# Runge-Kutta recurrence beside attention: the residual sum x1 moved from VectorE to ScalarE and GpSimd, and waits that are always met added to two instruction streams

### What is the reference?

```python
def rk4_step(q, p, drive, coupling, bias):      # DT = 0.01, four derivatives
    # derivative: i = tanh(q) @ coupling.T
    #   dq = q - q**3/3 - p + drive + i + bias;  dp = 0.08*(q + 0.7 - 0.8*p)
    q_next = clip(q + DT/6*(dq1 + 2*dq2 + 2*dq3 + dq4), -20, 20)
    p_next = clip(p + DT/6*(dp1 + 2*dp2 + 2*dp3 + dp4), -20, 20)

def reference(x, cond, ...):                    # x: (128, 64, 512), cond: (128, 512)
    # L0: 64 steps, each needs the one before; q of every step is kept
    x = x + scan(rk4_step, q0=cond, p0=cond, drive=x[:, t])
    # L1: RMS norm with scale and shift from cond, qkv = xn @ W_qkv, 16 heads,
    # RMS norm of q and k, softmax attention over the 64 steps, o + o @ W_out
    return x + L1(x, cond, W_emb, W_qkv, W_out, ...)
```

### What was edited?

In the tiles 1 to 6 VectorE makes no x1. The last stage of a step writes its raw sum to `q_raw` (two tiles of 8 steps, ordered by chunk, step and batch row) in place of `stage_out[3]`. For each two steps ScalarE scales q into `q_kept`, and GpSimd clips it and adds x, with 128x128 elements each; this stands in the slots 9, 17 and 25 of the tile and 2 of the next. In GpSimd's and ScalarE's streams it stands ahead of the rest of those slots' background of the tiles. The last addition to `qk_row` goes from slot 34 behind a tile to 35. The input x is laid out by tile, chunk, step and row, in DRAM and in SBUF. The tables `DVE_LINE_UP` and `ACT_LINE_UP` put 1 to 3 additional waits into a stage of VectorE or ScalarE, on a semaphore that has long been reached; the instructions behind them come that many places later in the stream. In ScalarE's stream they stand at a stage's end, in VectorE's ahead of `tanh_change`.

```diff
+        q_raw = [sb(f"q_raw{k}", [P, C, TT, B]) for k in range(2)]
+        q_kept = sb("q_kept", [P, C, 2 * B])
...
+        DVE_LINE_UP = [(17, 20), (41, 41), (50, 51), (56, 61), (71, 72), (121, 124), (134, 134), (155, 156), (166, 166), (173, 176), (196, 197), (208, 208)]
+        ACT_LINE_UP = [(1, 3), (34, 35), (51, 51), (64, 72), (72, 72), (74, 84), (87, 92), (132, 135), (147, 148), (155, 157), (174, 180), (187, 189), (206, 212), (219, 221), (232, 244), (240, 244), (247, 253)]
+        def line_up(eng, table, n):
+            for first, last in table:
+                if first <= n <= last:
+                    eng.wait_ge(ones_ready, 1)
...
-            return q_first if n == 0 else stage_out[(n - 1) % STAGES]
+            return by_chunk(q_first[:, :]) if n == 0 else stage_out_of(n - 1)
+        def stage_out_of(n):
+            t, s = divmod(n, STAGES)
+            return q_raw[t // TT % 2][:, :, t % TT, :] if s == STAGES - 1 else by_chunk(stage_out[s][:, :])
+        def x1_on_pool(tile):
+            return 0 < tile < LAST
+        def steps_of(a, k):
+            return a[:, :, k:k + X1_STEPS, :].rearrange("p c t b -> p c (t b)")
...
-        QK_ADD_AT, V_ADD_AT = [22, 22, 33, 34], [49, 50]
+        QK_ADD_AT, V_ADD_AT = [22, 22, 33, 35], [49, 50]
+        X1_STEPS, X1_AT = 2, [9 - SLOTS, 17 - SLOTS, 25 - SLOTS, 2]
...
# ScalarE, in background(slot) ahead of `for tile, i in at(slot)`
+                for tile, i in ((tile, slot - SLOTS * (tile + 1)) for tile in range(LAST) if x1_on_pool(tile)):
+                    if i in X1_AT:
+                        scale_q(tile, X1_AT.index(i) * X1_STEPS)
+            def scale_q(tile, k):
+                if k or tile > 1:
+                    act.wait_ge(x1_ready, TT * tile + k)
+                act.activation(q_kept[:, :, :], steps_of(q_raw[tile % 2], k), ACT.Copy, scale=to_q[0]).then_inc(q_scaled, 1)
...
# VectorE
-                add = dve.tensor_tensor(stage_out[n % STAGES][:, half], ps_couple[h], known[n % 2][:, half], ALU.add)
+                add = dve.tensor_tensor(stage_out_of(n)[:, pair(h), :], by_chunk(ps_couple[h]), by_chunk(known[n % 2][:, half]), ALU.add)
...
                 find_own(n)
-                if t:
+                if t and not x1_on_pool((t - 1) // TT):
                     add_x1(t - 1)
                 find_known(n)
...
# GpSimd, in background(slot) ahead of `for tile, i in at(slot)`
+                for tile, i in ((tile, slot - SLOTS * (tile + 1)) for tile in range(LAST) if x1_on_pool(tile)):
+                    if i in X1_AT:
+                        add_x1(tile, X1_AT.index(i) * X1_STEPS)
+            def add_x1(tile, k):
+                t = TT * tile + k
+                if k == 0 and tile >= 2:
+                    pool.wait_ge(x1_turned, tile - 1)
+                    pool.wait_ge(xg_ready, C * (tile - 1))
+                if k == 0:
+                    x_wait(pool, t)
+                pool.wait_ge(q_scaled, len(X1_AT) * (tile - 1) + k // X1_STEPS + 1)
+                pool.tensor_scalar(q_kept[:, :, :], q_kept[:, :, :], CLAMP, -CLAMP, ALU.min, ALU.max).then_inc(q_kept_ready, 1)
+                pool.wait_ge(q_kept_ready, len(X1_AT) * (tile - 1) + k // X1_STEPS + 1)
+                pool.tensor_tensor(steps_of(x1_tile[tile % 2], k), q_kept[:, :, :], steps_of(x_all[:, tile], k),
+                                   ALU.add).then_inc(x1_ready, X1_STEPS)
```

More of the change, by code:

```diff
@@ L20 @@
 STAGES = 4
+TILE_STEPS = 8
 P_SHIFT = ALPHA / BETA
@@ L92, in dram_in @@
         return nc.dram_tensor(name, shape, F32, kind="ExternalInput").ap()
-    x_T = dram_in("x_T", (P, T, C, B))
+    x_T = dram_in("x_T", (P, TILES, C, TT, B))
     cond_T = dram_in("cond_T", (P, C, B))
@@ L182, in fhn_attention_program @@
         q_limit, p_limit = scaled_factors[:, 2 * STAGES:2 * STAGES + 2], scaled_factors[:, 2 * STAGES + 2:2 * STAGES + 4]
-        x_all = sb("x_all", [P, T, CB])
+        x_all = sb("x_all", [P, TILES, C, TT, B])
         cond_sb = sb("cond_sb", [P, C, B])
         q_first = sb("q_first", [P, CB])
-        stage_out = [sb(f"stage_out{s}", [P, CB]) for s in range(STAGES)]
+        stage_out = [sb(f"stage_out{s}", [P, CB]) for s in range(STAGES - 1)]
+        q_raw = [sb(f"q_raw{k}", [P, C, TT, B]) for k in range(2)]
         tanh_step = [sb(f"tanh_step{k}", [P, CB]) for k in range(2)]
@@ L231, in fhn_attention_program @@
                     coup_f32[:, :, :].rearrange("p c n -> p (c n)").rearrange(all_tokens, b=B, t=T)]
-        x_flat = x_all[:, :, :].rearrange("p t x -> p (t x)")
+        x_flat = x_all[:, :, :, :, :].rearrange("p i c t b -> p (i c t b)")
         KT_duo = [a[:, 0:2 * N].rearrange("p (g b e k) -> p g b e k", g=G, b=2, e=2)
@@ L287, in fhn_attention_program @@
             sem(n) for n in ("x1_ready", "x1_sq_ready", "x1_sq_summed", "sumsq_ready", "mean_ready", "rms_col_ready"))
-        row_sq_ready = sem("row_sq_ready")
+        row_sq_ready, q_scaled, q_kept_ready = sem("row_sq_ready"), sem("q_scaled"), sem("q_kept_ready")
         xg_ready, xg_hi_ready, xg_lo_ready = sem("xg_ready"), sem("xg_hi_ready"), sem("xg_lo_ready")
@@ L329, in stage_in, with by_chunk @@
         def stage_in(n):
-            return q_first if n == 0 else stage_out[(n - 1) % STAGES]
+            return by_chunk(q_first[:, :]) if n == 0 else stage_out_of(n - 1)
+        def stage_out_of(n):
+            t, s = divmod(n, STAGES)
+            return q_raw[t // TT % 2][:, :, t % TT, :] if s == STAGES - 1 else by_chunk(stage_out[s][:, :])
+        def by_chunk(a):
+            return a.rearrange("p (c b) -> p c b", b=B)
         LAST = TILES - 1
@@ L412, in _ @@
                 sp.dma_start(coup_f32[:, c, :], coup_T[:, c, :]).then_inc(coup_in[c], 16)
-            x_cols = x_T.rearrange("p t c b -> p t (c b)")
             def load_x(k):
-                steps = slice(k * T // XCH, (k + 1) * T // XCH)
-                sp.dma_start(x_all[:, steps, :], x_cols[:, steps, :]).then_inc(x_in[k], 16)
+                tiles = slice(k * TILES // XCH, (k + 1) * TILES // XCH)
+                sp.dma_start(x_all[:, tiles], x_T[:, tiles]).then_inc(x_in[k], 16)
             load_x(0)
@@ L852, in scale_drive @@
                 rows = slice(steps[0], steps[-1] + 1)
-                act.activation(drive[tile % 2][:, rows, cols], x_all[:, tile * TT + steps[0]:tile * TT + steps[-1] + 1, cols],
+                act.activation(drive[tile % 2][:, rows, cols], x_all[:, tile, c, rows, :],
                                ACT.Identity, bias=bias_s[:, c:c + 1], scale=scale[:, 0:1]).then_inc(drive_ready, 1)
@@ L873, in tanh @@
                     act.wait_ge(input_ready, 2 * n + h + 1)
-                    act.activation(tanh_of(n)[:, half], stage_in(n)[:, half], ACT.Tanh, scale=to_q[s]).then_inc(tanh_f32_ready, 1)
+                    act.activation(by_chunk(tanh_of(n)[:, half]), stage_in(n)[:, pair(h), :], ACT.Tanh, scale=to_q[s]).then_inc(tanh_f32_ready, 1)
             for c in range(1, C, 2):
@@ L892, in _ @@
                         act.activation(coup_hi[:, c, :], coup_f32[:, c, :], ACT.Copy, scale=scale[:, 0:1]).then_inc(coup_hi_ready, 1)
-                act.activation(ps_sq if s else q1_sq[:, :], stage_in(n)[:, :], ACT.Square, scale=to_sq[s]).then_inc(sq_ready, 1)
+                act.activation(by_chunk(ps_sq if s else q1_sq[:, :]), stage_in(n), ACT.Square, scale=to_sq[s]).then_inc(sq_ready, 1)
                 if s == 0:
@@ L904, in _ @@
                 background(n)
+                line_up(act, ACT_LINE_UP, n)
             def spread_KT(i):
@@ L1115, in gather @@
                     dve.wait_ge(coupled, 2 * n + h + 1)
-                add = dve.tensor_tensor(stage_out[n % STAGES][:, half], ps_couple[h], known[n % 2][:, half], ALU.add)
+                t, s = divmod(n, STAGES)
+                if h == 0 and s == STAGES - 1 and t % TT == 0 and x1_on_pool(t // TT - 2):
+                    dve.wait_ge(x1_ready, t - TT)
+                add = dve.tensor_tensor(stage_out_of(n)[:, pair(h), :], by_chunk(ps_couple[h]), by_chunk(known[n % 2][:, half]), ALU.add)
                 if h == 0 or n % STAGES == 0:
@@ L1126, in clip_q @@
                     dve.wait_ge(floor_ready, 1)
-                stt(q1[:, :], stage_out[STAGES - 1][:, :], q_limit[:, 0:1], q_floor, ALU.min,
+                stt(by_chunk(q1[:, :]), stage_in(STAGES * t), q_limit[:, 0:1], by_chunk(q_floor), ALU.min,
                     ALU.max)._wait_ge(input_ready, 2 * STAGES * t + 2).then_inc(q1_ready, 1)
@@ L1135, in add_x1 @@
                     dve.wait_ge(xg_ready, C * (tile - 1))
-                stt(x1_tile[tile % 2][:, :, k, :], q1[:, :].rearrange("p (c b) -> p c b", b=B), q_scale[:, 0:1],
-                    x_all[:, t, :].rearrange("p (c b) -> p c b", b=B), ALU.mult, ALU.add)._wait_ge(q1_ready, t + 2).then_inc(x1_ready, 1)
+                if k == 0 and tile == LAST:
+                    dve.wait_ge(x1_ready, TT * LAST)
```

(11 more changed lines are left out.)

### What does the profiler show before the change?

One profiled execution on the slowest core, in us unless ns is written; L12 is line 12 of the kernel. 1 busy time (PEld: TensorE's weight loads), 2 busy tenths in 40 slices (PEclk: granted clock), 3 DMA queues, 4 the chain that ended last, 5 costly groups with the idle time before them and its releaser, 6 DMA issues.

```text
span 460.5 us, 23292 instructions; the slowest of 8 cores (454.4 to 460.5 us)
## 1 busy us (share of the span) xinstructions
PE 424.0 (92%) x7268; PEld 317.3 (69%) x7268; DVE 403.7 (88%) x2623; ACT 316.9 (69%) x1699; POOL 290.2 (63%) x620
## 2 busy tenths in 40 slices
PE   0399999999999999999999999999999997699995
PEld 0399777667776767677777777777776765577773
DVE  2799799999999999999999999999999975667760
ACT  1457575677878777877688777868785955665741
POOL 2438587358788778877676777686878663032343
PEclk9999999999999999999999999999999999599999
DMA  6990000010002000100200020002000202534441
GB/s 145 317 342 26 4 4 2 4 28 3 4 4 72 3 5 17 60 4 3 65 12 4 4 71 4 4 4 72 4 4 5 70 2 52 161 117 157 144 156 68
DMA packets 10410, 25.65 MB, mean 56 GB/s; under 512 B 1712, under 2 KB 1712, under 8 KB 9904
## 3 DMA queue, kind: packets, MB, share of 16 engines
q1 hardware_dynamic: 9712, 23.60, 16.0%
q10 hardware_dynamic: 576, 0.56, 0.5%
HBM read 15.77 MB, written 8.39 MB: 52 GB/s over the span
## 4 chain that ended last, share of the span: by engine, by line
PE 77%; DVE 8%; issue 5%; ACT 5%; DMA 3%; POOL 1%; ACTq 0%; POOLq 0%; DVEq 0%
PE psum L582 27%; PE psum L570 17%; PE psum L594 16%; PE psum L707 5%; DMA bias_col<-bias_c 3%; PE psum L496 2%; PE psum L589 2%; PE psum L673 2%; DVE stage_out L1116 2%; DVE tanh_delta L1165 1%; PE psum L533 1%; DVE psum L1140 1%; PE psum L665 1%; PE psum L684 1%; PE psum L617 1%
## 5 line engine op out<-in xcount | busy, mean ns | idle before, releaser
L582 PEld LDWEIGHTS psum<-tanh_delta,coup_hi 128*128 128x128 f16 x4096 | 121.5, 96 | 35.8 <-DVE tanh_delta L1165 13.1
L582 PE MATMUL psum<-tanh_delta,coup_hi 128*128 128x16 f16 x4096 | 144.6, 170 | 1.2 <-DVE tanh_delta L1165 0.7
L594 PE MATMUL psum<-coup_hi,ident 128*128 128x256 f16 x628 | 125.2, 270 | 1.2 <-DVE stage_out L1116 0.9
L874 ACT ACTIVATE tanh_f<-stage_out 128x32 f32<-128x32 f32 x384 | 67.5, 221 | 66.8 <-DVE stage_out L1116 64.9
L1410 POOL TENSOR_TENSOR pd_part<-p_part,drive 128x64 f32<-128x64 f32 x192 | 60.1, 326 | 45.9 <-ACT p_part L860 45.7
L1116 DVE TENSOR_TENSOR stage_out<-psum,known 128x32 f32<-128x32 f32 x512 | 74.8, 186 | 5.8 <-PE psum L582 2.7
L1140 DVE SCALAR_TENSOR_TENSOR psum<-stage_out,psum 128x64 f32<-128x64 f32 x320 | 70.5, 220 | 0.1
L594 PEld LDWEIGHTS psum<-coup_hi,ident 128*128 128x128 f16 x628 | 43.7, 96 | 34.7 <-issue 32.5
L582 PEld LDWEIGHTS psum<-tanh_moved,coup_lo 128*128 128x128 f16 x1000 | 46.8, 98 | 24.4 <-issue 18.2
L582 PE MATMUL psum<-tanh_moved,coup_lo 128*128 128x16 f16 x1000 | 61.5, 170 | 0.9 <-DVE stage_out L1116 0.7
L1165 DVE TENSOR_TENSOR tanh_delta<-tanh_f,psum 128x32 f16<-128x32 f32 x384 | 59.1, 188 | 1.4 <-ACT tanh_f L874 0.8
(11 more groups left out here) (160 smaller groups left out, 923.7 us busy)
## 6 DMA issues: line engine op xcount, KB each, us to landing
x_all<-v_scratch SPq DMA_DIRECT2D x8, 512.0 KB, 4.1
v_scratch<-v_row SPq DMA_DIRECT2D x14, 256.0 KB
wqkv_f<-w_qkv SPq DMA_DIRECT2D x1, 3072.0 KB, 25.3
x_all<-x_T SPq DMA_DIRECT2D x4, 512.0 KB, 26.4
wemb_f<-w_emb SPq DMA_DIRECT2D x1, 2048.0 KB, 16.0
x_scratch<-x_row SPq DMA_DIRECT2D x8, 256.0 KB
x_in<-x_scratch SPq DMA_DIRECT2D x8, 256.0 KB, 4.4
out<-wemb_f SPq DMA_DIRECT2D x8, 256.0 KB, 4.0
```

The source lines that it names most:

```text
L582: mm = pe.matmul(ps_chunk(chunk), w[:, k, chunk * P:(chunk + 1) * P], x[:, k, :], start=(anew and k == 0 and chunk % 2 == 0), stop=(k == C ...
L594: pe.matmul(ps_fill[:, 0:FILL_PIECE], ident_16[:, :], coup_hi[:, 0, 0:FILL_PIECE], start=False, stop=True, skip_group_check=True)
L874: act.activation(tanh_of(n)[:, half], stage_in(n)[:, half], ACT.Tanh, scale=to_q[s]).then_inc(tanh_f32_ready, 1)
```

### How fast was the old version?

| what | value |
|---|---|
| median of 3 runs | 461.05 us |
| the profiled execution, its span | 462.04 us, 460.5 us |
| TensorE busy | 424.0 us, 92% |
| VectorE (DVE) busy | 403.7 us, 88% |
| ScalarE (ACT) busy | 316.9 us, 69% |
| GpSimd (POOL) busy | 290.2 us, 63% |
| granted clock, mean of the slowest core | 0.984 |

### Faster or slower?

New time over old: 1.0186, so slower.

The changed kernel takes 469.8 us, the median of 4 runs (468.75 to 470.44), against 461.19 us for the kernel before in the same comparison: a ratio of 1.0186, 95% interval [1.0162, 1.0211]. It is 8.6 us slower.

The account below looks back on a forecast made before the run. It took a loop from stage to stage through ScalarE, VectorE and TensorE, with VectorE hardly idling, as the bound. The sum was 461.05 - 2.4 - 2 + 8 = 464.7 us; predicted 464.5 us, range 457.5 to 468.5 us.

Parts of the forecast that it names:

- the sum's term of 8 us: Delay behind GpSimd's two added operations: 4 us in slot 9, 3 us in slot 17, 1 us in slot 25.
- The savings: VectorE's steps without x1 save 2.4 us, and the added waits may get about 2 us.
- Savings of VectorE: Stage 3 without x1 ends as stage 2 does: 0.05 us saved a step, 48 steps, 2.4 us.
- The met waits: Added waits move short stalls of an engine's stream to places where it idles, saving about 2 us.
- The slot in which the operations precede the sum of xg_lo and the clip: Slot 9: a 1.1 us delay against 0.28 us slack makes base some 0.8 us late in 5 tiles, 4 us.
- Slot 17: GpSimd looks as full as in slot 9, about 0.5 us slack: 0.6 us late in 5 tiles, 3 us.
- Slot 25: GpSimd's operations there may give 0.2 us of delay in 6 tiles, 1 us.
- this delay: ScalarE's copy delays a tanh by up to 0.2 us where four heads are summed; most hides in GpSimd's delay.
- strongest way to the other side: GpSimd's additions fit its idle times, only savings are left: 457.0 us; chance of faster by over 0.3% was 0.27.

### Why the direction was right and the size was not

The prediction was 464.5 us with a range of 457.5 to 468.5 us, slower as the likeliest case, on the ground that GpSimd's two operations stand ahead of a chain without a gap to what VectorE needs at a step's start. It came out slower, at 469.8 us, 8.6 us above the kernel before in place of the 3.5 us forecast, and outside the range.

The main cause is shown in three ways. With GpSimd's clip and addition left out and all else kept, the kernel took 458.4 us, 11.4 us less than the changed one. With the same two operations put behind the clip of p and not ahead of it, it took 460.1 us. With two useless operations of their size added to GpSimd in the same slots of the kernel before, that one took 470.0 us. So it is their place in GpSimd's order that costs: VectorE waited 8.6 us in 15 waits for pd_part (p clipped and taken from the drive, which a step's first stage needs), against 0.6 us before.

The step that failed is the sum's term of 8 us for what stands behind GpSimd's operations. The two operations alone cost 11.4 us: 10.1 us in the stages of tiles 1 to 7 (median of the cores), and the rest fits the falls of TensorE's clock, 0.9 to 3 us a core, which the sum did not have. The savings, forecast as 4.4 us, came to 3.7 us: 458.4 us without the two operations against 462.1 us for the kernel before in the same comparison.

Term by term:

- Savings of VectorE: forecast were 0.05 us in each of 48 steps, 2.4 us. The eight last stages of the steps of a tile, which held x1, went from 77.3 to 74.7 us over seven tiles in the kernel without GpSimd's part, 2.6 us. The size is right. The forecast had the matmuls end the stage; the rows have `known`, which `gather` starts behind. VectorE's own operation took 0.28 us, but `known`, its next one, has to wait for `own` to end in any case: it starts 0.33 us behind the start of `own` with x1 between them and 0.26 us without. In the kernel before, then in the changed one:

```profile
213.92 0.23 DVE L1170 SCALAR_TENSOR_TENSOR own<-psum,stage_out 128x64 f32<-128x64 f32 x1
214.06 0.28 DVE L1136 SCALAR_TENSOR_TENSOR x_tile<-psum,scaled_factors,x_all 128x64 f32<-128x64 f32 x1
214.25 0.21 DVE L1175 TENSOR_TENSOR known<-psum,own 128x64 f32<-128x64 f32 x1
```

```profile
123.94 0.23 DVE L1214 SCALAR_TENSOR_TENSOR own<-psum,stage_out 128x64 f32<-128x64 f32 x1
124.20 0.22 DVE L1219 TENSOR_TENSOR known<-psum,own 128x64 f32<-128x64 f32 x1
124.47 0.29 DVE L1158 TENSOR_TENSOR q_raw<-psum,known 128x32 f32<-128x32 f32 x2
```

- The met waits: forecast 2 us; measured 2.4 us, 462.5 us without and 460.1 us with them in the kernel with GpSimd's part behind the clip. Right in size.
- The slot in which the operations precede the sum of xg_lo and the clip: forecast 0.8 us in 5 tiles, 4 us; stage 12 grew by 0.85 to 0.91 us in five tiles, 4.6 us over all. The mechanism and the slack of 0.28 us were right. The delay of 1.1 us was right by luck: pd_part lands 1.1 to 1.2 us later against the last `gather`, but the two hold GpSimd for 0.88 us only, and it first waits 0.47 us for ScalarE's copy, which the sum left out.
- Slot 17: forecast 3 us, by way of pd_part alone. Measured were 1.7 us in stage 19 and 2.1 us in stage 20. The step that failed here was to follow GpSimd only to VectorE: the norm of the heads came late as well, and TensorE, which had to turn them, stood 0.55 us ahead of the recurrence's own matmuls. This costs most in the tiles 2 and 3, where a piece of `wout_lo` of 0.73 us stands ahead as well. The slack of about 0.5 us for pd_part was there in the tiles 4 to 6; in 2 and 3 pd_part landed 0.03 us ahead of its reader already in the kernel before. With GpSimd's part left out stage 20 was still 0.85 us longer than before, so of the 3.8 us some 3.2 go with GpSimd's operations, if taken against that kernel.
- Slot 25: forecast 0.2 us in 6 tiles, 1 us; measured 2.6 us in stage 28, 0.1 to 0.8 us a tile, of which 0.4 us stay with GpSimd's part left out. In the kernel before pd_part landed there only 0.22 us ahead of its reader, as the rows below show, and in tiles 2 and 3 a piece of `wout_lo` of 0.73 us stands in GpSimd's stream just ahead. This term was less than half of what it measured.

```profile
236.54 0.32 POOL L1392 TENSOR_TENSOR pd_part<-drive,p_state 128x64 f32<-128x64 f32 x1
```

```profile
237.08 0.22 DVE L1140 SCALAR_TENSOR_TENSOR base<-psum,pd_part 128x64 f32<-128x64 f32 x1
```

- Slots 2 and 9 cost 0.4 us in stage 4 and 0.5 us in stage 10, which the sum had put at nothing. The latter is not GpSimd's: it is as long (9.75 us for 9.23) with GpSimd's part left out. There ScalarE's copy of 0.29 us stands ahead of four heads' sums, and the tanh behind them starts in tile 3 0.42 us behind the `gather` that it reads, against 0.29 us in the kernel before. The forecast had seen this delay and had it hide.
- The clock was not in the sum at all. TensorE idled for the late inputs, and then the granted clock fell to 0.50 in stretches of the recurrence, where it had been 1.00 throughout; each fall cost 0.9 to 1.2 us, and the slowest core had three, some 3 us. The core medians of the stages leave the falls out and show 7.9 us more for tiles 1 to 7, the slowest core showed 10.8 us more than that same core before. The Trainium skill, page "TensorE: Matmul & The Clock Gate", section "Part 1: The HAM clock gate", has the gate follow how busy TensorE was lately, between two levels. The trace of the changed kernel agrees as to the levels, 1.00 and 0.50, and as to the order of events, idle first and then the fall; no run here took the idle time away and kept the late base, so how much idle time it takes isn't shown.

The forecast's strongest way to the other side, that GpSimd's additions fit into its idle times and leave about 457 us, is what happens behind the clip, less some 2 us of new waits and with 460.1 us as the outcome. The idle times exist, but just behind pd_part, and the change used others.

### What carries over to other kernels?

On an engine that works in order, ask for each added operation which results stand behind it in the stream, and compare its length with the slack of each of them, read as the landing of the result against the start of its reader; here 0.28 us of slack met a delay of 1.1 us, while 0.5 us of idle time lay one operation later in the same stream. Follow every reader, also on TensorE, and count what feeds the added operation first. Where a recurrence keeps TensorE busy at the upper clock, a new stall can cost more than its own length, as the falls of 0.9 to 1.2 us behind stalls of 0.8 us did here, and the slowest of the eight cores sets the time.

### What had not been expected of the hardware

The granted clock fell on different cores in different tiles although all ran the same program with the same lateness to 0.1 us: one to three falls a core of 0.9 to 1.2 us each. The kernel before had none on any core, nor had the three kernels that left out or moved GpSimd's part; the kernel before with the useless operations had one on three cores.

Waits that are always met, 1 to 3 in a stage on two engines, made the kernel 2.4 us faster. With them short stalls of 0.1 us and more come at other places of an engine's stream. Such a stall is seen as idle time with every input there, as when VectorE started its sum 0.26 us behind the end of `known` with TensorE's product there too. What these stalls are was not tried.
